# Attention across the batch: features on partitions, sums made by TensorE

## The diff under test

Features now lie on partitions and tokens along them. For each turn VectorE multiplies q and k for all pairs (s, t); TensorE sums over the 16 features by a product with a matrix of ones and zeros (`ones_of`), for all heads, into one PSUM tile of 128 x 8 x 128. The softmax runs on that tile. TensorE then spreads each head's weights over its 16 feature rows (`spread`), VectorE multiplies them, straight from PSUM, with v, and TensorE sums over t by products with the identity that add up in PSUM (`AV`). GpSimd keeps only the small norm steps, ScalarE copies q, k, v and the result out of PSUM. The weights are reordered on the host. The turns are unrolled, and pieces of the next turn (`T` transposes, `QKV` projections) are put into the gaps between the spreading steps; each piece takes one of two PSUM banks in rotation.

```diff
+LAST_TILE = NT - 1
+SUBS = [(par, ch, side) for par in range(2) for ch in range(2) for side in range(2)]
+
+
+def front_of(p):
+
+    turns = [("T", (k, g), p) for g in range(2) for k in range(KD)]
+    return turns + [("QKV", (m, g), p) for g in range(2) for m in (2, 0, 1, 3)]
+
+
+def gaps_of(p):
+
+    nxt = front_of(p + 1) if p < LAST_TILE else []
+    late = nxt[6:]
+    gaps = {k: late[k - 1:k] for k in range(1, 7)}
+    gaps[7] = [("AV", j, p) for j in (1, 3, 0, 2)] + [("PROJ", j, p) for j in range(4)]
+    return nxt[0:2], nxt[2:6], gaps
+
+
+def lanes_of(par, side):
+
+    if side == 0:
+        return [(1, 0, 0, 3 + par), (2, 1, 0, 4), (3, 2, 0, 4)]
+    return [(0, 3, 0, 1 + par), (2, 4, 4, 1 + par), (3, 5, 4, 3 + par)]
...
-        qkv = [sb(f"qkv{z}", [P, B, QKV]) for z in range(2)]
-        prod = sb("prod", [P, 2, NKV * B * QH * HDM])
+        low = sb("pairs_low", [P, 2, 2, 2, 4, P])
+        high = sb("pairs_high", [P, 2, 2, 2, B, P])
...
-                for s in range(B):
-                    for g in range(POOL_G, NKV):
-                        ins = nc.vector.tensor_tensor(*scores_of(z, s, g), ALU.mult)
-                    chain(c, dve, c.s["v_chain"], ins)
-                    dve.wait_ge(c.s["products_ready"], n("pr", s + 1))
-                    src = prod[:, s % 2, 0:(s + 1) * D].rearrange("p (g t h e) -> p g t h e", g=NKV, h=QH, e=HDM)
-                    to = sc[:, :, s, 0:s + 1].rearrange("p (g h) t -> p g t h", g=NKV)
-                    if s == 0:
-                        src, to = src[:, :, 0], to[:, :, 0]
...
-                for s in range(B):
-                    for g in range(POOL_G, NKV):
-                        ins = nc.vector.tensor_tensor(*values_of(z, s, g), ALU.mult)
-                    chain(c, dve, c.s["v_chain"], ins)
-                    dve.wait_ge(c.s["products_ready"], n("pr", B + s + 1))
-                    src = prod[:, s % 2, 0:(s + 1) * D].rearrange("p (n t) -> p n t", t=s + 1)
...
+            def products(p, ch):
+                if ch == 0:
+                    drained(dve, ("QKV", (2, 1), p))
+                    drained(dve, ("QKV", (0, 1), p))
+                    if p:
+                        for j in range(4):
+                            full(dve, ("AV", j, p - 1))
+                else:
+                    drained(dve, ("QKV", (1, 1), p))
+                for i in range(B):
+                    ins = nc.vector.tensor_tensor(pairs(i // 2)[:, ch, i % 2, 0:i + 1, :],
+                                                  qT[:, ch, i:i + 1, :].to_broadcast([P, i + 1, P]), kT[:, 0:i + 1, :],
+                                                  ALU.mult)
+                ins.then_inc(s["products_ready"], 1)
+
+            def softmax(p):
+                dve.wait_ge(s["scored"], p + 1)
+                nc.vector.tensor_tensor(sm[:, :, :], S, later[:, :].unsqueeze(2).to_broadcast([P, B, P]), ALU.add)\
+                  .then_inc(s["scores_read"], 1)
+                dve.wait_ge(s["scores_read"], p + 1)
+                steps(nc.vector.tensor_reduce(mx[:, :], sm[:, :, :].rearrange("p t n -> p n t"), AX.X, ALU.max))
+                nc.vector.tensor_tensor(sm[:, :, :], sm[:, :, :], mx[:, :].unsqueeze(1).to_broadcast([P, B, P]),
+                                        ALU.subtract).then_inc(s["cross_shifted"], 1)
+                dve.wait_ge(s["cross_exped"], p + 1)
+                steps(nc.vector.tensor_reduce(mx[:, :], sm[:, :, :].rearrange("p t n -> p n t"), AX.X, ALU.add))
+                steps(nc.vector.reciprocal(mx[:, :], mx[:, :]))
+                nc.vector.tensor_tensor(pr, sm[:, :, :], mx[:, :].unsqueeze(1).to_broadcast([P, B, P]), ALU.mult)\
+                  .then_inc(s["cross_probs"], 1)
+
+            def weighted(p):
+                drained(dve, ("QKV", (3, 1), p))
+                for k, (par, ch, side) in enumerate(SUBS):
+                    dve.wait_ge(s["expanded"], len(SUBS) * p + k + 1)
+
+                    def part(j0, nj, bank, t0, n):
+                        src = c.bank[:, bank:bank + nj, 0:n * P]
+                        v = vT[p % 2][:, t0:t0 + n, :].rearrange("p t n -> p (t n)").unsqueeze(1)\
+                            .to_broadcast([P, nj, n * P])
+                        out = (low, high)[j0 // 2][:, j0 % 2:j0 % 2 + nj, ch, par, t0:t0 + n, :]\
+                            .rearrange("p j t n -> p j (t n)")
+                        return nc.vector.tensor_tensor(out, src, v, ALU.mult)
+
+                    lanes = lanes_of(par, side)
+                    ins = part(lanes[0][0], 1, *lanes[0][1:])
+                    if side == 0:
+                        ins = part(2, 2, *lanes[1][1:])
+                    else:
+                        for j, bank, t0, n in lanes[1:]:
+                            ins = part(j, 1, bank, t0, n)
+                    ins.then_inc(s["weighted"], 1)
+
+            def added(p, j):
+                x = ("PROJ", j, p)
+                full(dve, x)
+                ys = c.y[:, 2 * j:2 * j + 2, p, :]
+                emptied(nc.vector.tensor_tensor(ys, ys, bank_of(x).rearrange("p (t n) -> p t n", t=2), ALU.add), x)

+            nc.vector.memset(c.bank[:, 4:6, :], 0.0).then_inc(s["scores_out"], 1)
+            stats(0)
+            norm(0)
+            stats(1)
+            norm(1)
+            dve.wait_ge(s["aux"], 5)
+            products(0, 0)
+            products(0, 1)
+            for p in range(NT):
+                softmax(p)
+                weighted(p)
+                if p + 2 < NT:
+                    stats(p + 2)
+                if p + 2 < NT:
+                    norm(p + 2)
+                for j in range(2):
+                    added(p, j)
+                if p < LAST_TILE:
+                    products(p + 1, 0)
+                for j in range(2, 4):
+                    added(p, j)
+                if p < LAST_TILE:
+                    products(p + 1, 1)
+            c.v_steps = steps.done
...
+                    if kind == "AV":
+                        pe.wait_ge(s["weighted"], len(SUBS) * p + (7 if i == 1 else 8))
+                        out = bank.rearrange("p (c a n) -> p c a n", c=2, n=P)
+                        for t in range(2 * i + 1):
+                            nc.tensor.matmul(bank, c.ident[:, :],
+                                             pairs(i)[:, :, :, t, :].rearrange("p c a n -> p (c a) n"),
+                                             start=(t == 0), stop=False)
+                        ins = nc.tensor.matmul(out[:, :, 1, :], c.ident[:, :], pairs(i)[:, :, 1, 2 * i + 1, :],
+                                               start=False, stop=True)
+                    if kind == "PROJ":
+                        drained(pe, ("AV", i, p))
+                        for a in range(2):
+                            for ch in range(2):
+                                ins = nc.tensor.matmul(bank[:, a * D:(a + 1) * D], aoT[:, ch, 2 * i + a, :],
+                                                       wp[:, ch, :], start=(ch == 0), stop=(ch == 1))
+                    filled(ins, x)
...
+            def score(p):
+                if p:
+                    pe.wait_ge(s["weighted"], len(SUBS) * p)
+                else:
+                    pe.wait_ge(s["scores_out"], 3 * SLOTS + 1)
+                    pe.wait_ge(s["aux"], 5)
+                for ch in range(2):
+                    pe.wait_ge(s["products_ready"], 2 * p + ch + 1)
+                    for t0 in (0, 4):
+                        for par in (1, 0):
+                            for j in range(4):
+                                n = min(4, 2 * j + par + 1 - t0)
+                                if n > 0:
+                                    ins = nc.tensor.matmul(S[32 * j:32 * j + 32, t0:t0 + n, :],
+                                                           ones_of[:, 2 * par + ch, :],
+                                                           pairs(j)[:, ch, par, t0:t0 + n, :],
+                                                           start=(ch == 0 and par == 1), stop=(ch == 1 and par == 0),
+                                                           tile_position=(0, 32 * j))
+                ins.then_inc(s["scored"], 1)
+
+            def expand(p, k):
+                par, ch, side = SUBS[k]
+                if k == 0:
+                    pe.wait_ge(s["cross_probs"], p + 1)
+                if len(SUBS) * p + k >= 2:
+                    pe.wait_ge(s["weighted"], len(SUBS) * p + k - 1)
+                for j, bank, t0, n in lanes_of(par, side):
+                    ins = nc.tensor.matmul(c.bank[:, bank, 0:n * P], spread[32 * j:32 * j + 32, 2 * par + ch, :],
+                                           pr[32 * j:32 * j + 32, t0:t0 + n, :], start=True, stop=True)
+                ins.then_inc(s["expanded"], 1)
+
+            pe.wait_ge(s["load"], loaded)
+            work(front_of(0))
+            for p in range(NT):
+                first, second, gaps = gaps_of(p)
+                score(p)
```

(105 more changed lines are left out.)

278 lines of the change are left out of this document (81 added, 197 removed).

## What the kernel has to compute

```
for each of 512 tokens n, heads h (group g = h // 4), batch rows s:
    q[s], k[s], v[s] = layer_norm(y[s, n]) @ qkv_weight.T     (384 = 4 x (4 + 2) x 16)
    score[h, s, t]   = sum over 16 features of q[s, h] * k[t, g],   t <= s
    p[h, s, :]       = softmax(score[h, s, :] / 4)
    out[s, h]        = sum over t of p[h, s, t] * v[t, g]
    y[s, n]         += out[s] @ proj_weight.T
```

## Baseline

| | before |
|---|---|
| kernel, median of 3 | 3574.12 us |
| profiled execution | 3577.54 us, span 3575.8 us |
| TensorE busy, whole span | 3028.1 us (85%) |
| VectorE busy, whole span | 1778.1 us (50%) |
| the stage: first load to last addition | 2770.2 to 3117.0 us of the span |
| products of queries and keys begin in the first turn | 2804.5 us |
| granted TensorE clock, 2766 to 3117 us | 0.64 |
| busy there: TensorE / VectorE / ScalarE / GpSimd | 118.87 / 261.61 / 27.04 / 140.06 us |

### Profiler output for the unedited kernel

The page is one execution under the profiler, slowest core; times in us unless marked ns, Lnnn a source line. Parts: engine busy times, 40 slices in busy tenths (PEclk is TensorE's granted clock), DMA queues, the critical chain, the costliest instruction groups (busy, mean ns, idle before and its releaser), DMA issues. The chain is left out here.

```text
span 3575.8 us, 41710 instructions
## 1 busy us (share of the span) xinstructions
PE 3028.1 (85%) x16004; PEld 1984.5 (55%) x16004; DVE 1778.1 (50%) x4228; ACT 1226.4 (34%) x2457; POOL 1063.5 (30%) x1089
## 2 busy tenths in 40 slices
PE   4999999985899999999999999999997433279993
PEld 1444444443566666666666665666665222278883
DVE  3445555533555554444444445455553687751114
ACT  0334443431434444443444444443442000012222
POOL 1111212222333222222222222233332343404554
PEclk7678988877899999999999999999998666659997
DMA  4000000001200000000000000000000000012325
GB/s 118 14 16 16 18 14 16 16 5 54 95 4 7 5 16 29 1 1 1 11 29 1 1 1 11 29 5 5 10 6 5 8 0 0 24 61 71 80 77 166
DMA packets 65357, 93.41 MB, mean 26 GB/s; under 512 B 10067, under 2 KB 53334, under 8 KB 64112
## 3 DMA queue, kind: packets, MB, share of 16 engines
q1 hardware_dynamic: 57480, 74.43, 7.0%
q0 software_dynamic: 7680, 16.32, 1.8%
HBM read 59.18 MB, written 27.36 MB: 24 GB/s over the span
## 5 line engine op out<-in xcount | busy, mean ns | idle before, releaser
L1434 PE MATMUL bank<-h2T,w 128*128 128x512 f32 x1024 | 484.2, 606 | 12.6 <-ACT h2T L1339 12.6
L1466 PE MATMUL bank<-w,gT 128*128 128x256 f32 x2048 | 464.4, 380 | 0.0
L1105 POOL TENSOR_TENSOR prob<-prob,rsum 128x512 f32<-128x512 f32 (+1 forms) x256 | 238.1, 951 | 650.9 <-DVE rsum L1257 650.9
L1466 PEld LDWEIGHTS bank<-w,gT 128*128 128x128 f32 x2048 | 379.5, 190 | 46.9 <-issue 0.5
L1434 PEld LDWEIGHTS bank<-h2T,w 128*128 128x128 f32 x1024 | 180.2, 190 | 199.1 <-issue 181.3
L1374 ACT ACTIVATE gT<-bank,vec 128x512 f32<-128x512 f32 x256 | 175.3, 687 | 331.5 <-PE bank L1434 331.1
L787 PE MATMUL bank<-prob,probT 18*128 18x512 f32 (+3 forms) x1024 | 224.6, 541 | 42.1 <-ACT y L691 22.6
L1263 DVE COPY probT<-bank 128x1024 f32<-128x1024 f32 (+1 forms) x128 | 139.2, 1088 | 241.2 <-PE bank L1482 241.2
L1348 ACT ACTIVATE prob<-prob,least 128x256 f32<-128x256 f32 (+1 forms) x512 | 240.1, 474 | 17.2 <-DVE least L1229 16.9
L1409 PE MATMUL bank<-wtok,hT 128*128 128x512 f32 x512 | 227.2, 597 | 1.0 <-ACT hT L1339 1.0
L596 DVE TENSOR_TENSOR bank<-bank,mask 128x512 f32<-128x512 f32 x128 | 86.0, 695 | 266.3 <-PE bank L772 266.2
(11 more groups left out here) (275 smaller groups left out, 5449.3 us busy)
## 6 DMA issues: line engine op xcount, KB each, us to landing
w<-in_W SPq DMA_DIRECT2D x8, 1024.0 KB, 5.2
expert_parts<-zeros SPq DMA_DIRECT2D x8, 1024.0 KB, 16.0
we<-in_we SPq DMA_DIRECT2D x16, 512.0 KB
rows<-modulation SPq DMA_DIRECT2D x40, 128.0 KB, 2.9
x<-in_x SPq DMA_DIRECT2D x8, 512.0 KB, 9.8
prob<-score SPq DMA_DIRECT2D x64, 64.0 KB, 2.4
probT<-score SPq DMA_DIRECT2D x64, 64.0 KB, 2.4
y<-expert_parts SPq DMA_DIRECT2D x8, 512.0 KB, 8.8
```

Of the source, the lines that this page charges most:

```text
L1105: nc.gpsimd.tensor_tensor(two, two, rsum[:, at:at + 2].unsqueeze(2).to_broadcast([P, 2, width]), ALU.mult).then_inc(s["probs"], 1)
L1434: ins = nc.tensor.matmul(M[m % 2][:, :], w1[:, k, m * P:(m + 1) * P], h2T[:, k, :], start=(k == 0), stop=(k == KD - 1))
L1466: ins = nc.tensor.matmul(M[i][:, (t % 2) * D:(t % 2 + 1) * D], gT[:, m, t * P:(t + 1) * P], w2[:, m, :], start=(m == 0), stop=(m == MF - 1))
```

## A guess before measuring

The prediction took VectorE to bound the stage, working 64 of 81 us a turn. Opening, three turns and last turn, 45 + 3 x 67 + 50 = 296 against 347 us, gave 3524 us, 8 times in 10 between 3494 and 3560.

## Timing with the edit

The kernel now needs 1.6% less time.

The kernel with the change takes 3516.36 us (median of 4, 3515.13 to 3517.65) against 3573.30 us of the kernel before beside it (median of 4): a ratio of 0.984, 95% interval 0.9823 to 0.9857, so 57 us are gone.

A forecast was written before the change was run, and what follows sets the result against it.

The forecast's parts named there:

- The step that failed: In the old stage's turns, 81.4 us apart: VectorE's products and sums over features and keys fill nearly all of that.
- VectorE's work, a turn: Work left to VectorE in a new turn: products 11, products from PSUM 13, softmax 7, norm and additions 9, together 40 us.
- TensorE's work, a turn: New turn: projections 15, scores 6, spreading 7, sums over keys 17, output 7, turns 4, some 56 us.
- softmax: First part of the new turn: 9 us, while TensorE projects the next tile.
- spreading and weighting: Part of the new turn after the softmax: spreading and weighting with the remaining projections between, 18 us.
- sums over keys: Part of the new turn after the weighting: 16 us on the path.
- output, additions, products: Late in the new turn: two output pieces, two additions and two blocks of products by VectorE, 17 us.
- second half of the scores: Last part of the new turn: 3 us.
- clock behind the products: TensorE waits during VectorE's products and its clock falls for a few us after: a turn of 67 us, not 63.
- turn: One new turn, its parts taken one after another with the clock's fall: 67 us.
- opening, last turn: Opening, one chain of norm, eight projections and products, ends near 45 us; the last turn takes about 50 us.
- The way to a slower end: Clock stays near 0.66 through the stage: a turn takes 88 us, kernel near 3595 us; chance of slower 0.10.

## Afterwards

### Why the prediction was right in its total and wrong about the source

**The main cause.** The largest part of the gain that one edit isolates is not a sum at all: the copies of q, k and v left VectorE for ScalarE. With that alone the kernel before went from 3573.8 to 3547.7 us, 26 us, where the whole change brought 57. The count from the other side agrees in size: leaving out all work for the next tile of 128 tokens (norm, projection, copies) brought 33 us in the kernel before but only 11 us in the change, so 22 us of the gain are next-tile work that left the path. The two numbers overlap and are not to be added: the first holds about 9 us of the opening, the second also the norm, and a granted clock that falls by some 0.1 in the stage when TensorE has this work no longer. The sums themselves brought little. With the sums over keys put back on VectorE the change took 3510.1 us, no more than the 3516.4 us with them on TensorE. The sums over features were worth 20 us when left out of the kernel before (3552.9 us; 13 us by the length of the stage), but cost 15 us when TensorE made them once more in the change (3531.4 us; 19 us by the stage of its slowest execution). What remains between the two kernels without next-tile work is 33 us of the stage. By their traces it is the output step, 36 us shorter over the four turns (nothing is transposed there any more, and half of the projection and the additions lies beside products), and an opening 6 us shorter, less 8 us of a longer softmax; the two steps that hold the sums, 30 us shorter and 31 us longer, cancel. No run isolates these parts, and left-out parts do not add up exactly, since each moves the waits of the others.

**Two rivals fell.** That the gain came from TensorE's clock: extra products that nothing reads raised the granted clock of the kernel before from 0.64 to 0.85 in the stage and left it at 3577.7 us; where VectorE waits for the output, the clock had been 0.85 already. That it came from GpSimd no longer multiplying beside VectorE: taking GpSimd's half of the products away in the kernel before cost 26 us (3599.1 us), though it made each of VectorE's products cheaper.

**The step that failed.** The prediction said that VectorE's products and sums over features and keys fill nearly all of a turn of 81.4 us. The rows it named for this, two additions and one softmax step, do not show it. VectorE's groups in the stage of the kernel before (busy us, mean ns of one; then idle time before) do:

```profile
L1712 DVE TENSOR_TENSOR prod<-cross_probs,qkv 128x64 f32<-128x64 f32 (+7 forms) x64 | 59.0, 962 | 0.6
L1688 DVE TENSOR_REDUCE cross_scores<-prod 128x16 f32<-128x256 f32 (+7 forms) x32 | 43.4, 1355 | 4.4
L1716 DVE TENSOR_REDUCE cross_out<-prod 128x256 f32<-128x256 f32 (+7 forms) x32 | 43.3, 1353 | 4.4
L1681 DVE TENSOR_TENSOR prod<-qkv 128x64 f32<-128x64 f32 (+7 forms) x64 | 37.1, 620 | 0.6
```

Products and sums are 45.7 us a turn, 56%. The rest was mainly the next tile's norm and copies with their waits (some 12.4 us, by the last turn, which has none), the softmax, and 12.5 us of output in which VectorE waited for TensorE. From that step followed the reading that the gain comes from moved sums, which the runs do not bear out: with the sums over keys back on VectorE the change was 6 us faster, not slower, and those over features cost TensorE about what leaving them out of VectorE's work saved.

**Why the total held all the same.** It was not made by taking the moved work from the old turn, but by laying out the new turn from durations, and there most terms were near:

| term | forecast | measured |
|---|---|---|
| VectorE's work, a turn | 40 us | 39.2 us |
| TensorE's work, a turn | 56 us | 57.6 us |
| softmax | 9 us | 9.7 us |
| spreading and weighting | 18 us | 21.0 us |
| sums over keys | 16 us | 15.6 us |
| output, additions, products | 17 us | 16.3 us |
| second half of the scores | 3 us | 3.5 us |
| clock behind the products | 4 us | none on the path there |
| turn | 67 us | 66.1 us |
| opening, last turn | 45, 50 us | 42.2, 50.7 us |
| stage | 296 us | 292.0 us |
| kernel | 3524 us | 3516.4 us |

So the total was right without the reason being right, and in part by luck: the 4 us put aside for the clock were not needed where they stood and made up for the 3 us missing from the spreading. In the 40 us of VectorE's work two roundings offset each other: the weighting from PSUM comes to 12.4 us by the prediction's own row, not 13 (12.3 measured), and seven softmax passes to 8.6, not 7 (8.4 measured, in six).

**The term that was mis-sized.** Spreading and weighting took 21.0 us in the first turn and 22.1 in the second, not 18. TensorE waits 3.50 us for ScalarE within the softmax, and the first two pieces of projection behind that wait take 5.15 us, where they took 3.70 us when ScalarE made its copies ahead of the exponential and the wait was 0.20 us, so that the spreading starts 1.6 us after its weights are ready (2.7 us in the second turn); the spreading steps and the projections between them then fill 19.4 us, with TensorE busy in all of it. The prediction had put 4 us for the clock behind the products; there the slower scores of the first half are covered by VectorE's next products, and what the clock cost on the path stood ahead of the spreading. That this sets the length of the stretch is read from the trace; the run meant to take the wait away only moved it.

**The way to a slower end did not come.** It needed a granted clock near 0.66, as in the kernel before, through the turns; it was 0.95, with TensorE at work for 58 of 66 us. That a small move can bring a lower clock back in part was shown: with the exponential put behind two copies, the wait of 3.5 us moved to just ahead of the spreading, between whose first steps two pieces of projection (one in later turns) took 3.78 us each instead of 1.98, and the kernel took 3524.7 us, 8 us more. The Trainium skill, in "TensorE: Matmul & The Clock Gate", section "What's actually happening", says of the gate that "the default state is throttled, and activity releases the throttle"; the trace agrees, with 3.78 us a piece behind the wait and 1.98 us later in the same stretch.

### What to carry to other kernels

Before pricing a move of work between engines, list what fills the stretch on the bound engine row by row: the named work may be little more than half, and small copies for the next tile, which wait for another engine in the middle of this one, can cost as much as the sums around them (26 us for the copies here, 20 for the sums over features). Move such copies to an idle engine first; here that edit of a few lines alone brought 26 us, where the whole change brought 57. And when a wait can't be removed but moved, leave it where the work behind it is covered by another engine.

### What the hardware showed that was not expected

- A reduction of 128 x 1024 elements in groups of 8 took 1.22 us on VectorE when the 8 lie next to each other, and 1.90 us when they lie 128 elements (512 bytes) apart, as in the new softmax. With two such reductions a turn, the softmax pays about 1.4 us for them.
- GpSimd multiplying beside VectorE, both from SBUF, holds VectorE up strongly: 1.50 us for a product of 448 elements of weights and values on VectorE, 0.85 us when GpSimd makes none. Even so its half of the products was worth 26 us. The Trainium skill, in "SBUF — State Buffer", section "SBUF: two separate sides", calls the port pair that the two engines share an exclusive lock, taken by a VectorE operation with two inputs in SBUF against a GpSimd operation that reads SBUF; the trace agrees in kind, with those two numbers.
- A wait of 3.5 us of TensorE can cost more behind it than in it: in the kernel with the moved exponential the spreading stretch of the first turn grew from 19.4 to 25.5 us, with the granted clock at 0.62 in the 12 us around its start and 1.00 in 12 us near its end. In the next two turns it grew to 22.7 us.
